# A router's gate with its 8 weight columns stationary, its tokens moving, and the logits transposed back

## What was changed

The gate's product had 128 tokens stationary and the 8 weight columns moving, so that the logits came out with tokens on partitions: 12 matmuls of 8 columns per chunk. Now the 8 weight columns are stationary and 512 tokens move: 3 matmuls per chunk, with logits on 8 partitions. VectorE copies them to SBUF and TensorE transposes them back in four pieces, one slot later, into a bank of their own. In the last body `hf2` is made by VectorE (scaled and shifted, out of PSUM) and no longer by a second ScalarE activation; for the last chunk it stays on ScalarE. In the first expert chunk the max, exponential and ranking of the last chunk's logits stand one half-step later.

```diff
--- before.py
+++ after.py
@@ -64,15 +64,15 @@
     GUARD_AT, GAB_AT, GA_AT, GA_OUT_AT = 2, 9, 12, 14
     MHI0_AT, MHI1_AT = 9, 0
 
-    X2T_AT, GATE_AT = (4, 6, 7), (8, 9, 11)
+    X2T_AT, GATE_AT, LOGIT_AT = (4, 6, 7), (8, 9, 11), (9, 10, 12)
     ROOT_AT, H2_AT, GEXP_AT = 1, (4, 6, 8), 12
     VAR_AT, XN2_AT, H2L_AT = 1, (2, 3, 4), (6, 7, 8)
-    LOG_AT, TOP_AT = 12, 13
+    LGT_AT, LOG_AT, TOP_AT = (8, 9, 11), 12, 13
 
     OT_BY, DIV_BY, CT_BY, CHI_BY, CLO_BY = 2, 1, 3, 2, 2
     OUT_BY, RES_BY, VAR_BY, ROOT_BY, XN2_BY = 5, 4, 4, 7, 7
-    X2T_BY, H2_BY, H2L_BY, GATE_BY, LOG_BY = 10, 10, 10, 12, 12
-    GEXP_BY, SCORE_BY, TOP_BY, CWT_BY, CWT_OUT_BY = 13, 13, 14, 17, 17
+    X2T_BY, H2_BY, H2L_BY, GATE_BY, LGT_BY, LOG_BY = 10, 10, 10, 12, 12, 13
+    GEXP_BY, SCORE_BY, TOP_BY, CWT_BY, CWT_OUT_BY = 14, 14, 15, 17, 17
     EARLY_CWT_BY, EARLY_CWT_OUT_BY = 1, 1
     OUT_AT, RES_AT, ST2_AT = 15, 15, 1
     DMA = 16
@@ -163,6 +163,7 @@
         cwT = stage[:].bitcast(fp32).rearrange("p a g s -> p (a g s)")
         xn2 = [hiS[n][:].bitcast(fp32).rearrange("p a b -> p (a b)") for n in range(2)]
         hf2 = [gaB[:, 0:4, :].rearrange("p a b -> p (a b)"), gaB[:, 4:8, :].rearrange("p a b -> p (a b)")]
+        lgT = [OT[0:NE, 0, 2 * n:2 * n + 2, :].rearrange("p a b -> p (a b)") for n in range(2)]
         zb = ga_b[:, 0:4, :].rearrange("p a b -> p (a b)")
         yo = ga_b[:, 4:8, :]
         lg = sb("lg", [P, NT, NE])
@@ -176,7 +177,7 @@
         bank = [ctx.enter_context(nc.psum_tensor(f"bank{n}", [P, 512], fp32)) for n in range(8)]
         S_BANK, ST_BANK, PV_BANK, A_BANK, O_BANK, T_BANK = 0, 2, 4, 5, 6, 7
         Y_BANK, Z_BANK = 6, 7
-        GATE_BANK = (A_BANK, T_BANK)
+        GATE_BANK, LOGIT_BANK = (A_BANK, T_BANK), (S_BANK + 1, T_BANK)
         half_bank = bank[O_BANK][:, 0:S]
 
 
@@ -251,7 +252,10 @@
         x2T_done = sem("x2T_done")
         h2_ready = sem("h2_ready")
         h2l_ready = sem("h2l_ready")
-        gate_mm = sem("gate_mm")
+        hf2_ready = sem("hf2_ready")
+        lgT_mm = sem("lgT_mm")
+        lgT_ready = sem("lgT_ready")
+        lgT_read = sem("lgT_read")
         lg_ready = sem("lg_ready")
         route = sem("route")
         exp_gate = sem("exp_gate")
@@ -562,8 +566,9 @@
                 for k in range(CW // S):
                     b = c * (CW // S) + k
                     src = bank[x2_bank(c)][:, k * S:(k + 1) * S]
-                    act.activation(hf2[c % 2][:, k * S:(k + 1) * S], src, ACT.Identity, bias=mod[:, 3, b:b + 1],
-                                 scale=mod1[:, 4, b:b + 1])
+                    if c == EARLY:
+                        act.activation(hf2[c % 2][:, k * S:(k + 1) * S], src, ACT.Identity, bias=mod[:, 3, b:b + 1],
+                                       scale=mod1[:, 4, b:b + 1])
                     act.activation(H2h[:, c * CW + k * S:c * CW + (k + 1) * S], src, ACT.Identity,
                                  bias=mod[:, 3, b:b + 1], scale=mod1[:, 4, b:b + 1]).then_inc(h2_ready, 1)
 
@@ -861,6 +866,13 @@
 
             def h2_lo(c):
                 dve.wait_ge(h2_ready, 2 * c + 2)
+                if c < EARLY:
+                    for k in range(CW // S):
+                        b = c * (CW // S) + k
+                        last = dve.tensor_scalar(hf2[c % 2][:, k * S:(k + 1) * S], bank[x2_bank(c)][:, k * S:(k + 1) * S],
+                                                 mod1[:, 4, b:b + 1], mod[:, 3, b:b + 1], ALU.mult, ALU.add)
+                    last.then_inc(hf2_ready, 1)
+                    dve.wait_ge(hf2_ready, c + 1)
                 dve.tensor_tensor(H2l[:, c * CW:(c + 1) * CW], hf2[c % 2],
                                 H2h[:, c * CW:(c + 1) * CW].bitcast(fp32), ALU.subtract).then_inc(h2l_ready, 1)
 
@@ -878,10 +890,18 @@
             def per_expert(v, T):
                 return v[:].unsqueeze(1).to_broadcast([P, T.stop - T.start, NE])
 
+            def logits_out(c):
+                dve.wait_ge(lgT_mm, c + 1)
+                if c == 0:
+                    dve.wait_ge(otr_mm, TB * (NB - 1))
+                if c >= 2:
+                    dve.wait_ge(lgT_read, c - 1)
+                dve.tensor_copy(lgT[c % 2], bank[GATE_BANK[c // EARLY]][0:NE, :]).then_inc(lgT_ready, 1)
+
             def logits_less_max(part):
                 T = part_tiles[part]
-                dve.wait_ge(gate_mm, part + 1)
-                logits = bank[GATE_BANK[part]][:, T.start * NE:T.stop * NE].rearrange("p (t n) -> p t n", n=NE)
+                dve.wait_ge(lgT_read, (EARLY, NC)[part])
+                logits = bank[LOGIT_BANK[part]][:, T.start * NE:T.stop * NE].rearrange("p (t n) -> p t n", n=NE)
                 link(dve.tensor_reduce(out=r1[0][:, T], in_=logits, axis=AX.X, op=ALU.max))
                 dve.tensor_tensor(lg[:, T], logits, per_token(r1[0], T), ALU.subtract).then_inc(lg_ready, 1)
 
@@ -957,6 +977,8 @@
                         normalise2(XN2_AT.index(i))
                     if last and i in H2L_AT:
                         h2_lo(H2L_AT.index(i))
+                    if last and i in LGT_AT:
+                        logits_out(LGT_AT.index(i))
                     if last and i == LOG_AT:
                         logits_less_max(0)
                     if last and i == TOP_AT:
@@ -1012,6 +1034,8 @@
                     normalise2(NC - 1)
                 if half_step == H2L_BY:
                     h2_lo(NC - 1)
+                if half_step == LGT_BY:
+                    logits_out(NC - 1)
                 if half_step == LOG_BY:
                     logits_less_max(1)
                 if half_step == SCORE_BY:
@@ -1202,8 +1226,8 @@
                 pe.wait_ge(xn2_ready, c + 1)
                 if c == 0:
                     pe.wait_ge(max_done, SLOTS * NB)
-                if c >= 2:
-                    pe.wait_ge(h2_ready, 2 * (c - 1))
+                if c == 2:
+                    pe.wait_ge(hf2_ready, 1)
                 for k in range(CT):
                     last = pe.transpose(bank[x2_bank(c)][:, k * P:(k + 1) * P], xn2[c % 2][:, k * P:(k + 1) * P],
                                         ident[:])
@@ -1214,13 +1238,21 @@
                     pe.wait_ge(stage_ready, 4 * NB)
                     pe.wait_ge(gwsplit, 2)
                 pe.wait_ge(h2l_ready, c + 1)
+                if c in (1, 2):
+                    pe.wait_ge(lgT_ready, c)
+                here = slice(c * CW, (c + 1) * CW)
+                product(bank[GATE_BANK[c // EARLY]][0:NE, :], gwh[:], gwl[:], H2h[:, here], H2l[:, here])\
+                    .then_inc(lgT_mm, 1)
+
+            def logits(c):
+                pe.wait_ge(lgT_ready, c + 1)
+                if c == 0:
+                    pe.wait_ge(hf2_ready, 2)
                 for k in range(CT):
                     t = c * CT + k
-                    tk = slice(t * P, (t + 1) * P)
-                    last = product(bank[GATE_BANK[c // EARLY]][:, t * NE:(t + 1) * NE], H2h[:, tk], H2l[:, tk],
-                                   gwh[:], gwl[:])
-                if c >= EARLY - 1:
-                    last.then_inc(gate_mm, 1)
+                    last = pe.transpose(bank[LOGIT_BANK[c // EARLY]][:, t * NE:(t + 1) * NE],
+                                        lgT[c % 2][:, k * P:(k + 1) * P], ident[0:NE, 0:NE])
+                last.then_inc(lgT_read, 1)
 
             def cwT_chunk(c):
                 if c == 1:
@@ -1277,6 +1309,8 @@
                         normed2T(X2T_AT.index(i))
                     if last_body and i in GATE_AT:
                         gate(GATE_AT.index(i))
+                    if last_body and i in LOGIT_AT:
+                        logits(LOGIT_AT.index(i))
 
             bodies(pe, body)
             attend(NB - 1, (NB - 1) % 2, G - 1, 0)
@@ -1289,6 +1323,8 @@
                     u = 2 * n + part
                     prev = u - R
                     k = NX * c + prev // 2
+                    if isinstance(c, int) and u == 0:
+                        pe.wait_ge(lg_ready, 1)
                     if isinstance(c, int) and u == 1:
                         pe.wait_ge(exp_done, SLOTS * NB)
                     if isinstance(c, int) and u == 2:
@@ -1342,6 +1378,8 @@
                     normed2T(NC - 1)
                 if half_step == GATE_BY:
                     gate(NC - 1)
+                if half_step == GATE_BY + 1:
+                    logits(NC - 1)
                 if half_step == CWT_BY:
                     pe.wait_ge(cw_done, 2)
                     cwT_chunk(NC - 1)
```

## The computation

```python
h = layernorm(x) * (1 + ca) + sa
x = x + ga * attention(h)              # 16 heads of 8
h = layernorm(x) * (1 + cb) + sb
logits = h @ gate_w.T                  # 128 -> 8 experts
scores = softmax(logits)
idx = top_k(scores + gate_b, 2)        # weights: scores at idx, else 0
routed = sum_e cw[:, e] * expert_e(h)  # swiglu of two 128 -> 256 layers, then 128 -> 128
x = x + gb * (routed + shared(h))
```

## Baseline

| what | value |
|---|---|
| median of 3 runs | 363.7 us (361.87 to 365.97) |
| profiled execution, span | 365.1 us |
| TensorE (PE) busy | 324.1 us, 89% |
| VectorE (DVE) busy | 289.1 us, 79% |
| ScalarE (ACT) busy | 224.5 us, 62% |
| GpSimd (POOL) busy | 191.0 us, 52% |
| chain of waits | PE 72%, DVE 11%, ACT 6%, issue 5%, DMA 3% |

### Profiler output for the unedited kernel

How to read it: one execution, slowest core, us unless ns; L and a number is a source line. 1 busy time by engine, 2 the same in 40 slices (tenths; PEclk the granted TensorE clock), 3 DMA queues, 4 the chain that set the end, 5 groups by cost and what they waited for, 6 DMA issues and landing times.

```text
span 365.1 us, 6669 instructions
## 1 busy us (share of the span) xinstructions
PE 324.1 (89%) x1948; PEld 238.8 (65%) x1948; DVE 289.1 (79%) x577; ACT 224.5 (62%) x413; POOL 191.0 (52%) x256
## 2 busy tenths in 40 slices
PE   2368898999999999999599998869999999999974
PEld 2355666777777786867387675646777777776741
DVE  2779767788888888887642689997899999998982
ACT  1444678787878778777794457562645545464441
POOL 2079927474645555578000044744557577666770
PEclk9978999999999999999885899996999999999995
DMA  6800000000000000000000051102112311121210
GB/s 194 322 7 0 4 3 4 4 2 5 4 2 4 2 2 2 1 4 3 4 0 0 7 115 53 55 17 79 35 57 86 85 52 64 59 85 57 77 38 30
DMA packets 8071, 14.81 MB, mean 41 GB/s; under 512 B 2008, under 2 KB 2400, under 8 KB 7920
## 3 DMA queue, kind: packets, MB, share of 16 engines
q1 hardware_dynamic: 8032, 14.51, 12.5%
q10 hardware_dynamic: 16, 0.02, 0.0%
HBM read 13.15 MB, written 1.11 MB: 39 GB/s over the span
## 4 chain that ended last, share of the span: by engine, by line
PE 72%; DVE 11%; ACT 6%; issue 5%; DMA 3%; POOL 1%; POOLq 1%; DVEq 0%; SPq 0%; ACTq 0%
PE bank L1062 12%; PE bank L1064 11%; PE bank L1063 11%; PE bank L1145 9%; PE bank L1117 7%; PE bank L1317 7%; PE bank L1131 7%; DVE M L762 3%; PE bank L1175 2%; DMA F<-in_wmod 1%; PE bank L1160 1%; DMA cwB<-cw_scratch 1%; DVE F L1034 1%; DVE st L799 1%; PE bank L1187 1%
## 5 line engine op out<-in xcount | busy, mean ns | idle before, releaser
L762 DVE TENSOR_REDUCE M<-bank 128x2 f32<-128x512 f32 x128 | 85.5, 683 | 16.0 <-PE bank L1117 15.4
L462 POOL TENSOR_TENSOR F<-F 128x512 f32<-128x512 f32 x35 | 45.6, 1303 | 91.4 <-DVE F L1034 91.4
L537 ACT ACTIVATE F<-bank 128x512 f32<-128x512 f32 x128 | 73.6, 600 | 12.3 <-PE bank L1131 10.8
L1062 PE MATMUL bank<-Kx,w13h 128*128 (+1 forms) x144 | 70.4, 489 | 0.5 <-DVE F L988 0.5
L1117 PE MATMUL bank<-Kx,Qst 128*128 128x512 f32 x128 | 58.8, 464 | 8.5 <-DVE M L762 5.9
L425 POOL TENSOR_SCALAR Kx<-stage,cols 128x256 fp32r<-128x256 f32 x128 | 60.2, 490 | 0.0
L644 ACT ACTIVATE F<-bank,b 128x512 f32<-128x512 f32 x36 | 24.8, 688 | 54.9 <-PE bank L1064 54.9
L1131 PE MATMUL bank<-Qst,Kx 128*128 128x256 f32 x256 | 53.6, 295 | 4.8 <-ACT F L537 4.8
L1064 PE MATMUL bank<-Kx,w13h 128*128 (+1 forms) x144 | 57.5, 400 | 0.0
L1063 PE MATMUL bank<-Kx,w13l 128*128 (+1 forms) x144 | 57.5, 399 | 0.0
L422 POOL TENSOR_TENSOR Qst<-stage,zcol 128x256 fp32r<-128x256 f32 x32 | 19.8, 620 | 70.7 <-DVE stage L752 58.6
(11 more groups left out here) (139 smaller groups left out, 568.8 us busy)
## 6 DMA issues: line engine op xcount, KB each, us to landing
cwB<-cw_scratch SPq DMA_DIRECT2D x32, 256.0 KB, 3.2
F<-in_w SPq DMA_DIRECT2D x1, 2304.0 KB, 11.2
xs<-in_x SPq DMA_DIRECT2D x4, 256.0 KB, 4.8
Qst<-mhl SPq DMA_DIRECT2D x64, 4.0 KB
out_y<-ga_b SPq DMA_DIRECT2D x4, 256.0 KB
w<-in_w SPq DMA_DIRECT2D x1, 576.0 KB, 12.1
F<-in_wmod SPq DMA_DIRECT2D x1, 384.0 KB, 4.7
w<-in_w SPq DMA_DIRECT2D x1, 256.0 KB, 4.9
```

The source lines that it names most:

```text
L462: pool.tensor_tensor(av[r], X[r], sg[r], ALU.mult).then_inc(a_ready, 1)
L537: act.activation(pt[i % PE_RING], bank[ST_BANK + i % 2][:], ACT.Exp, scale=SCALE)\
L762: dve.tensor_reduce(out=M[:, par, i % 2, 2 * (i // 2):2 * (i // 2) + 2], in_=bank[S_BANK + i % 2][:].rearrange("p (a k) -> p a k", a=2), a ...
L1062: pe.matmul(out, hi, rhi, start=True, stop=False)
```

## Timing with the edit

The kernel now needs 2.4% more time.

The changed kernel took 371.94 us (median of 4 runs, 370.56 to 373.57) against 363.07 us (4 runs, 361.87 to 365.97) in the same comparison: ratio 1.0243, 95% interval 1.02 to 1.0287. It is slower by 8.9 us.

A forecast was written before the change was run, and what follows sets the result against it. The prediction took the chain of waits to run through TensorE almost without a gap. From 363.7 us it took 0.3 us for gate work net of stalls and copy, and 0.8 us for the clock: 362.6 us, range 357.5 to 366.5.

The forecast's parts named there:

- TensorE's own work: Gates of all chunks: long matmuls plus transposes give back about 1.0 us over three chunks, 0.2 us on the last.
- ScalarE gives slack and not time: Last body and start of expert stage: ScalarE loses six reads of about 0.58 us, which saves no time.
- The wait at chunk 1's gate: Last body: chunk 1's gate waits for chunk 0's copy, behind the third residual subtraction; 0.3 us of stalls counted.
- The last chunk's copy: First expert chunk: VectorE is nearly full, 4.90 of 5 us, so the 8x512 copy adds 0.6 us on the path.
- The clock: From 191 us on: long matmuls may let the clock fall later or recover sooner; 0.8 us gained in the mean.
- The rival: Last body: TensorE waits at copies, exponentials and routing slip, clock stays low longer; 366.5 us; slower by over 1% 0.12.

## Afterwards

### Why the prediction was wrong

The prediction was 362.6 us with a range up to 366.5; the kernel took 371.94 us, 8.9 us more than before.

**The main cause.** The new gate is a round trip, TensorE to VectorE and back, and at two places TensorE stands still until VectorE has come to the copy: 2.45 us in the last body ahead of chunk 1's gate, and 1.82 us in the first expert chunk ahead of the last chunk's transposes. In the traces of all kernels the two stages go with the waits ("old" is the gate of the kernel before in that stage, beside whatever else was changed):

| stage | gate | us, trace by trace |
|---|---|---|
| last gate to its weights' transposes | old | 13.02, 13.03, 13.04 |
| | new, transposes later, no wait | 13.94, 13.96, 13.96 |
| | new, wait of 1.8 us, clock at 1.00 behind it | 16.25, 16.25 |
| | new, wait of 1.8 us, clock low behind it | 17.17, 17.17, 17.25 |
| last body (mean granted clock) | old | 20.94 (0.76), 20.95 (0.76), 22.68 (0.66), 22.80 (0.65) |
| | new, wait of 2.3 to 2.5 us | 22.55 (0.77), 24.14 (0.72), 24.72 (0.69) |
| | new, `hf2` on ScalarE, wait of 2.2 us | 23.28 (0.78) |
| | new, copy first, wait of 0.8 us | 21.03 (0.81), 22.80 (0.71) |

So the second wait costs 2.3 us of its stage, the low clock that followed it in three of five traces about 1 us more, and the copy with the later half-step 0.9 us. The new gate with the first wait costs 1.6 to 2.3 us of the last body at about the same clock, and putting VectorE's copy ahead of its third subtraction gave 1.3 us back (24.14 and 22.80 us). Between the means of two traces of each kernel the two stages differ by 2.6 and 3.7 us, 6.3 us of the 8.9. In whole kernels the same edits moved more: with the new gate for the last chunk only, transposes one half-step later took the time from 370.89 to 366.03 us, and with the whole change, the copy ahead took it to 367.14 us; part of that stands in stages that the edits don't touch.

The Trainium skill, "Trainium Architecture — The Big Picture", section "Inside one NeuronCore", says that each engine has its own instruction stream and that they synchronize only through semaphores. The trace agrees: the scores of later slots lay behind the waiting gate in TensorE's program, and none of them ran in those 2.45 us.

**TensorE's own work: right.** It was said to fall by about 1.2 us in all, with 3 long matmuls and four transposes for a chunk's 12 short ones. A gate's product now takes 3 x 0.43 us at the lower clock with 0.52 us for its four transposes, 1.81 us in place of 2.52, a little better than the 2.13 forecast; TensorE's busy time fell by 1.8 us.

**ScalarE gives slack and not time: right.** That ScalarE loses six reads was expected to save nothing. With `hf2` back on ScalarE the kernel took 371.29 us, much as the whole change, and the wait was 2.21 us.

**The wait at chunk 1's gate, sized 0.3 us: it took 2.45 us.** This is the step that failed first. The prediction named the right order, the copy behind the third residual subtraction, and then judged it by VectorE's load from 191 to 196 us, 0.63 of 5 us. That load didn't say when one piece of work could start, and it lay behind the place: from 186 to 191 us, with `hf2` as new work, VectorE is busy for 4.72 of 5 us (1.73 before). The trace of before held the times for a gate with `hf2` left on ScalarE: the third subtraction started at 190.42 us, for 0.69 us, after 1.61 us of waiting for ScalarE; with a copy of 0.67 us behind it (measured after) the result is there at about 191.8 us, while chunk 1's gate started at 189.6. The difference is 2.2 us, and 2.21 us were measured. In the changed kernel VectorE's own work filled the time without a gap, and the wait was 2.45 us.

**The last chunk's copy, sized 0.6 us: the stage grew by 4.2 us.** This is the larger of the two misses by time. The copy's own length was nearly right (0.67 us against 0.57), but the term left out who waits for it. VectorE runs behind TensorE in the expert stage: the gate's product was done at 235.1 us, VectorE came to the copy at 237.60, and TensorE stood from 236.5 to 238.33. From the last gate to the transposes of its routing weights it took 17.25 us in place of 13.04 (16.25 in the second trace). That the ranking stands one half-step later costs little: with the wait away this stage took 13.94 us.

**The clock, 0.8 us gained: no gain showed.** Long matmuls in place of 36 short ones were to bring the clock back sooner. The mean granted clock of the last body was 0.66 and 0.76 before and 0.72 and 0.69 after, so neither kernel has the better of it. With the copy first, the clock was 0.94 from 191 to 196 us and the last body 1.65 us shorter than in the first trace of before, though no shorter than in the second (20.94 us). The Trainium skill, "TensorE: Matmul & The Clock Gate", section "What's actually happening", has it that throttled is the default state and activity releases it. Between the stretch behind that wait and the one without it that holds: the one with the wait in front has the lower clock. But in the second trace of the changed kernel the clock stayed at 1.00 behind the same wait (1.84 us), and with `hf2` on ScalarE too (1.85 us), so the wait alone doesn't settle it.

**The rival was the right one, and too cheap.** The way to a slower kernel was given as waits at the copies with a low clock behind them, at 366.5 us. The waits were the mechanism, a lower clock in the last body was not shown; the kernel came out 5 us above its price.

**What stays open.** With both waits away the kernel still took 369.13 us, and with the new gate in the last body only, 369.15 us, with 5 and 7 us between the fastest and the slowest run (6 us in the ten runs of the kernel before, again). In two traces of kernels with the new gate in the last body (both waits away, the change a second time) TensorE came to the last body at 182.87 and 184.47 us; in eight others, of both forms, at 179.96 to 181.37. The edits touch nothing in that part. In those two traces the granted clock is between 0.50 and 0.70 from 36 to 44 us, where it is 1.00 in the second trace of the kernel before. Whether kernels with the new gate meet this more often isn't shown: it is two of their six traces and none of four. About 3 us of the 8.9 aren't explained by the two stages, and neither are some 3 to 4 of the 5 us that these two kernels take above the kernel before (364.09 and 364.02 us in their comparisons).

### What to carry to other kernels

Before a piece of work is split into a round trip over another engine, write down three times from the trace: when the first half is done, when the other engine's program comes to its part (not how busy it is), and when the first engine's program comes to the second half. The other engine starts its part at the later of the first two; add the part's length and take off the third time, and what is left is the wait. What hangs on the result is delayed with it: a wait of 1.84 us lengthened its stage by 2.3 us, and by 3.2 us where the clock fell behind it. Put the return trip where the slower engine has already been: moving four transposes by one half-step shortened their stage by 3.2 us, swapping two pieces of VectorE work the last body by 1.3 us at the same clock. And trace a kernel twice before a difference between stages is read: its last body alone differed by 1.7 us between two traces of the same kernel.

### What the runs showed of the hardware

- A wait of 1.8 us on TensorE in the expert stage was followed by matmuls at 0.43 us in place of 0.23 for some 3 us, beginning about 1.7 us after the wait had ended, in three of five traces. In the other two the clock stayed at 1.00 behind the same wait, and the stage was 1.0 us shorter (16.25 us against 17.2).
- Four transposes of 8x128 with 8 moving columns took 0.41 us at the full clock and 0.52 to 0.59 us in stretches of the lower one: they don't double as the 512-column matmuls do (0.23 and 0.43 us).
- The same kernel, traced twice, differed by 4.5 us (365.1 and 360.6 us), 2.5 us of it behind the last weights' transposes: the clock was 0.50 from 246 to 251 us in the first and 1.00 in the second:

```profile
246.00:251.00 5.00, 5.00 (x12) 3.18 (x13) 4.31 (x7) 0.59 (x1) 2.15 (x2) 0.50 0.16 56
```

```profile
246.00:251.00 5.00, 5.00 (x20) 3.49 (x19) 4.93 (x8) 2.04 (x4) 3.08 (x3) 1.00 0.05 7
```

- The start varied too. Second trace of the kernel before, then of the changed one, from 36 us on:

```profile
36.00:40.00 4.00, 3.55 (x27) 2.97 (x25) 3.05 (x6) 1.31 (x3) 4.00 (x9) 1.00 0.00 1
```

```profile
36.00:40.00 4.00, 3.71 (x15) 2.89 (x14) 3.16 (x6) 2.48 (x4) 4.00 (x9) 0.51 0.00 0
40.00:44.00 4.00, 3.93 (x20) 3.40 (x18) 1.87 (x4) 0.50 (x2) 4.00 (x10) 0.63 0.01 3
```
